# Mixture 0: blocks 0 and 1 picked by TensorE with one-hot products, tables and zeros made earlier, routers' products in two parts

### Which function is being tuned?

```python
# layer 0
x = x + tanh(g_xattn[0]) * attention0(layernorm(x), ctx_1024, ctx_1024, ...)
x = x + tanh(g_ffn[0]) * ffn0(layernorm(x), router_w, gate_w, up_w, down_w)

def ffn0(hidden_states, router_w, gate_w, up_w, down_w):     # E = 8, H = 256, I = 704
    router_logits = jnp.einsum('sbh,eh->sbe', hidden_states, router_w)
    routing_indices = jnp.argmax(router_logits, axis=-1)
    out = jnp.zeros_like(hidden_states)
    for e in range(E):
        mask = (routing_indices == e)[..., None]
        xe = jnp.where(mask, hidden_states, 0.0)
        g = jnp.einsum('sbh,ih->sbi', xe, gate_w[e])
        u = jnp.einsum('sbh,ih->sbi', xe, up_w[e])
        ye = jnp.einsum('sbi,hi->sbh', jax.nn.silu(g) * u, down_w[e])
        out = out + jnp.where(mask, ye, 0.0)
    return out
```

### What does the change do?

- Mixture 0 makes its tables (and zeros, in buffers of their own) on GpSimd in unit 9 of the attention ahead, and SyncE writes the zeros to DRAM then, ahead of the router's weights.
- Blocks 0 and 1 of mixture 0 are no longer loaded from the sorted tensor. VectorE makes, for each tile of 128 tokens, a 128x256 matrix that has a one where a token's place is that column; TensorE sums the products of tokens and these matrices over 16 tiles in one bank, which gives both blocks already transposed. ScalarE copies them out. The one-hot matrices lie in the fourth weight buffer, so the fourth weight load waits for these products.
- TensorE's order in mixture 0: ranks, carried keys, these products, carried values, experts.
- All four first weight loads come ahead of the row loads, which begin at block 2.
- The router's products are issued as tiles 0 to 4, 5 to 12, 13, 14 and 15 in units 33, 34, 35, 36 and 38, and no longer as tiles 0 to 12, 13, 14 and 15 in units 33, 35, 37 and 39. This holds for mixture 1 too.

```diff
@@ -373,6 +373,8 @@
             self.carried, self.late, self.first = [], [], self.projections(0)
         else:
             self.carried = [x for x in self.projections(1) + self.projections(0) if x[1] != "q"]
+            if self.layer == 1:
+                self.carried.sort(key=lambda x: x[1])
             self.late = [x for x in self.projections(2) + self.projections(3) if x[1] == "k" or x[:2] == (2, "v")]
             self.first = [x for x in self.projections(0) if x[1] == "q"]
         at_first = {"k": (0, 1), "v": (1, 2, 3, 3), "q": (4, 5)}
...
@@ -503,9 +505,9 @@
         for x in self.late:
             self.pe_project(x)
-    def carry_pe(self, g):
+    def carry_pe(self, g, kinds="kv"):
         for x in self.carried:
-            if x[0] == g:
+            if x[0] == g and x[1] in kinds:
                 self.pe_project(x)
     def pe(self):
...
@@ -532,8 +534,8 @@
                 self.pe_project(x)
             if u >= 4 and u % 2 == 0 and u // 2 - 2 < B:
                 self.pe_out_project(u // 2 - 2)
-            if u > units and u % 2 == 1:
-                self.ahead.pe_route(u // 2 - 4)
+            if u - units in (1, 2, 3, 4, 6):
+                self.ahead.pe_route({1: 4, 2: 12, 3: 13, 4: 14, 6: 15}[u - units])
...
@@ -1183,6 +1187,13 @@
         self.router = c.high("router", [P, KD, 8])
         if self.shared:
             self.bias8, self.shared_w = c.high("gate_bias", [P, 8]), c.high("shared_w", [P, self.wide])
+        self.at_once = 0 if self.shared else 2
+        if self.at_once:
+            self.ramp, self.step, self.reset = c.high("ramp", [P, B, 8]), c.high("block_step", [P, 8, B]), c.high("reset", [P, 8, B])
+            self.index, self.ones8 = c.high("block_index", [P, self.blocks, 8]), c.high("ones8", [P, 8])
+            self.places = c.high("places_at_once", [P, self.at_once * P])
+            self.zeros = c.high("zeros", [P, 2 * D])
+            self.make_lasting()
         self.ahead_limit = c.limit
         self.router_loaded, self.shared_loaded = c.named("router_loaded", 16), c.named("shared_loaded", 16)
         self.routed, self.logits_kept = c.named(f"router_logits{layer}"), c.named(f"router_logits_kept{layer}")
...
@@ -1190,11 +1201,29 @@
+    def make_lasting(self):
+        self.xs = self.c.dram(f"sorted_x_{self.layer}", [self.blocks * P, D], F32)
+        self.tables_set, self.zeroed = self.c.named("route_tables"), self.c.named("sorted_x_zeroed", 16)
     def ahead_pool(self, u):
-        pass
+        if self.at_once and u == 9:
+            self.pool_tables()
+    def sp_zeros(self):
+        q, blocks = self.c.nc.sync, self.blocks
+        q.wait_ge(*self.tables_set.at(4))
+        half = blocks * P // (2 * P)
+        q.dma_start(self.xs[0:half * 2 * P, :].rearrange("(p n r) d -> p n (r d)", p=P, r=2),
+                    self.zeros[:, None, :].to_broadcast([P, half, 2 * D])).then_inc(*self.zeroed.up())
+        if blocks % 2:
+            q.dma_start(self.xs[half * 2 * P:, :], self.zeros[:, 0:D]).then_inc(*self.zeroed.up())
     def ahead_sp(self):
         c, q = self.c, self.c.nc.sync
+        if self.at_once:
+            self.sp_zeros()
         q.dma_start(self.router, c.d[f"L{self.layer}_router"]).then_inc(*self.router_loaded.up())
         if self.shared:
             q.dma_start(self.bias8, c.d["L1_gate_bias"].to_broadcast([P, 8])).then_inc(*self.router_loaded.up())
...
@@ -1219,27 +1248,30 @@
         self.weights = [t("expert_w", [P, self.wide]) for _ in range(self.nw)]
         block_rows = t("block_rows", [P, self.nr, D])
         self.rows = [block_rows[:, i, :] for i in range(self.nr)]
-        self.zeros = block_rows[:, 0:2, :].rearrange("p r d -> p (r d)")
+        if self.at_once:
+            self.one_at_place = self.weights[self.nw - 1][:, 0:B * 2 * P].rearrange("p (b s) -> p b s", b=B)
         self.cols = [t("block_T", [P, KD, P]) for _ in range(2)]
         self.silu = [t("silu", [P, 2 * P]) for _ in range(2)]
         self.hid = [t("hidden", [P, self.chunks, P]) for _ in range(2)]
         self.youts = [t("block_out", [P, D]) for _ in range(3)]
-        self.xs = c.dram(f"sorted_x_{self.layer}", [blocks * P, D], F32)
         self.ys = c.dram(f"sorted_y_{self.layer}", [blocks * P, D], F32)
-        self.ramp, self.step, self.reset = t("ramp", [P, B, 8]), t("block_step", [P, 8, B]), t("reset", [P, 8, B])
-        self.index = t("block_index", [P, blocks, 8])
+        if not self.at_once:
+            self.zeros = block_rows[:, 0:2, :].rearrange("p r d -> p (r d)")
+            self.ramp, self.step, self.reset = t("ramp", [P, B, 8]), t("block_step", [P, 8, B]), t("reset", [P, 8, B])
+            self.index, self.ones8 = t("block_index", [P, blocks, 8]), t("ones8", [P, 8])
+            self.make_lasting()
         self.logits, self.equal, self.top = t("logits", [P, B, 8]), t("equal", [P, B, 8]), t("top", [P, B])
         self.picks = [t("pick", [P, B, 8]) for _ in range(topk)]
         self.both = t("either_pick", [P, B, 8]) if topk == 2 else self.picks[0]
         self.total, self.upto = t("tile_totals", [P, 8, B]), t("totals_upto", [P, 8, B])
         self.more, self.nblk = t("more", [P, 8, B]), t("nblk", [P, 8])
-        self.end, self.ones8, self.base = t("end_block", [P, 8]), t("ones8", [P, 8]), t("base", [P, 8])
+        self.end, self.base = t("end_block", [P, 8]), t("base", [P, 8])
         self.rank, self.tmp8 = t("rank", [P, B, 8]), t("tmp8", [P, B, 8])
         self.past, self.eid = t("past", [P, blocks, 8]), t("expert_row", [P, blocks])
         self.eid_i = t("expert_row_int", [P, blocks], I32)
         self.pos = [t("pos", [P, B]) for _ in range(topk)]
         self.prob = t("router_prob", [P, B, 8]) if self.shared else None
-        self.tables_set, self.zeroed = sig("route_tables"), sig("sorted_x_zeroed", 16)
+        self.marked, self.at_once_picked = sig("ones_at_places"), sig("blocks_at_once")
         self.prob_made = sig("router_prob")
         self.picked, self.ranked = sig("picks"), sig("ranks")
         self.ids_set, self.pos_set = sig("block_experts"), sig("token_places")
...
@@ -1258,11 +1290,23 @@
     def pe_turn_block(self, i):
         c, t = self.c, self.c.nc.tensor
         o = c.turn((self.layer, "block", i))
-        t.wait_ge(*self.rows_loaded[i % self.nr].at(i // self.nr + 1))
+        t.wait_ge(*self.rows_loaded[i % self.nr].at((i - self.at_once) // self.nr + 1 if i % self.nr >= self.at_once else i // self.nr))
         for k in range(KD):
             mm = c.transpose(c.banks[o][:, k * P:(k + 1) * P], self.rows[i % self.nr][:, k * P:(k + 1) * P])
         mm.then_inc(*self.rows_turned.up())
         c.freed[o] = self.cols_kept.at(i + 1)
+    def pe_blocks_at_once(self):
+        c, t, wide = self.c, self.c.nc.tensor, self.at_once * P
+        o = c.turn((self.layer, "at once"))
+        for b in range(B):
+            t.wait_ge(*self.marked.at(b + 1))
+            for k in range(KD):
+                mm = t.matmul(c.banks[o][:, k * wide:(k + 1) * wide], c.xn[:, b, k * P:(k + 1) * P], self.one_at_place[:, b, :],
+                              start=b == 0 and k == 0, stop=b == B - 1, skip_group_check=True)
+        mm.then_inc(*self.at_once_picked.up())
+        c.freed[o] = self.cols_kept.at(self.at_once)
     def pe_up(self, s):
         c, t, inter = self.c, self.c.nc.tensor, self.inter
...
@@ -1310,15 +1354,18 @@
         c.take(1, 2, 3, 4, 5)
         if not self.shared:
             self.pe_rank()
-            for g in (1, 0):
-                self.behind.carry_pe(g)
+            self.behind.carry_pe(1, "k")
+            self.behind.carry_pe(0, "k")
+            self.pe_blocks_at_once()
+            self.behind.carry_pe(1, "v")
+            self.behind.carry_pe(0, "v")
         for s in range(len(self.steps) + 1):
             if s < len(self.steps):
                 kind, i = self.steps[s]
-                if kind == "routed" and i == 0:
+                if kind == "routed" and i == 0 and not self.at_once:
                     self.pe_turn_block(0)
                 self.pe_up(s)
-                if kind == "routed" and i + 1 < self.blocks:
+                if kind == "routed" and self.at_once <= i + 1 < self.blocks:
                     self.pe_turn_block(i + 1)
             if s >= 1:
                 self.pe_down(s - 1)
...
@@ -1366,8 +1413,9 @@
         else:
             for g in (1, 0):
                 self.behind.carry_act(g)
+            self.act_cols_at_once()
         for s, (kind, i) in enumerate(self.steps):
-            if kind == "routed" and i == 0:
+            if kind == "routed" and i == 0 and not self.at_once:
                 self.act_cols(0)
             for n, gr in enumerate(self.groups):
                 number = s * len(self.groups) + n
...
@@ -1386,9 +1434,16 @@
             self.behind.carry_act(0)
         self.behind.late_act()
+    def act_cols_at_once(self):
+        c, a, n = self.c, self.c.nc.scalar, self.at_once
+        a.wait_ge(*self.at_once_picked.at(1))
```

(50 more changed lines are left out.)

### What did one profiled run look like?

One profiled execution on the slowest core, in us unless ns is written; L12 is line 12 of the kernel. 1 busy time (PEld: TensorE's weight loads), 2 busy tenths in 40 slices (PEclk: granted clock), 3 DMA queues, 4 the chain that ended last, 5 costly groups with the idle time before them and its releaser, 6 DMA issues.

```text
span 2184.6 us, 39079 instructions
## 1 busy us (share of the span) xinstructions
PE 2018.1 (92%) x15561; PEld 1506.7 (69%) x15561; DVE 1194.3 (55%) x2693; ACT 745.4 (34%) x1487; POOL 568.1 (26%) x758
## 2 busy tenths in 40 slices
PE   7998799978999999997998999979999999999798
PEld 3555688844569999983554566758867777676687
DVE  4665122259974222227776777567724545456687
ACT  4442111134321111123444444222234343332674
POOL 2321200056534100016433655400000000000376
PEclk9998899999989999997999999999999999999799
DMA  3002677611106399951101211773200000000000
GB/s 102 2 2 99 255 290 287 235 49 35 39 9 224 134 331 334 331 172 52 59 12 54 82 77 63 266 305 110 85 1 1 1 1 1 1 11 11 1 18 23
DMA packets 64183, 227.37 MB, mean 104 GB/s; under 512 B 13826, under 2 KB 38914, under 8 KB 49027
## 3 DMA queue, kind: packets, MB, share of 16 engines
q1 hardware_dynamic: 59396, 212.29, 27.1%
q0 software_dynamic: 4608, 12.59, 1.8%
HBM read 183.43 MB, written 41.42 MB: 103 GB/s over the span
## 4 chain that ended last, share of the span: by engine, by line
PE 81%; DVE 9%; ACT 4%; issue 3%; POOL 2%; DMA 1%; SPq 0%; DVEq 0%; POOLq 0%; ACTq 0%
PE bank L1288 15%; PE bank L1302 7%; PE bank L917 6%; PE bank L1890 5%; PE bank L1831 5%; PE bank L1778 4%; PE bank L464 4%; PE bank L487 4%; PE bank L138 3%; PE bank L424 3%; PE bank L975 3%; PE bank L910 3%; PE bank L985 3%; PE bank L2324 2%; PE bank L460 2%
## 5 line engine op out<-in xcount | busy, mean ns | idle before, releaser
L1288 PE MATMUL bank<-block_T,expert_w 128*128 128x128 f32 (+1 forms) x2352 | 279.8, 277 | 1.6 <-issue 1.6
L1288 PEld LDWEIGHTS bank<-block_T,expert_w 128*128 128x128 f32 (+1 forms) x2352 | 271.2, 189 | 14.0 <-issue 9.3
L1492 DVE TENSOR_TENSOR hidden<-silu,bank 128x256 f32<-128x256 f32 x202 | 78.6, 390 | 283.4 <-ACT silu L1379 283.4
L155 POOL TENSOR_SCALAR ln_var_eps<-ln_mean_var 128x1 f32<-128x1 f32 x128 | 30.9, 241 | 778.8 <-DVE ln_mean_var L150 778.4
L1379 ACT ACTIVATE silu<-bank 128x256 f32<-128x256 f32 x202 | 72.5, 359 | 403.4 <-PE bank L1288 402.0
L1302 PE MATMUL bank<-expert_w,hidden 128*128 128x256 f32 (+1 forms) x588 | 141.6, 383 | 0.0
L627 DVE TENSOR_REDUCE row_max<-bank 128x4 bf16<-128x512 f32 x192 | 122.7, 680 | 10.4 <-PE bank L446 10.0
L1831 PE MATMUL bank<-x_normed,dispatch 128*128 128x256 f32 x512 | 117.4, 384 | 6.5 <-POOL dispatch L2086 6.5
L749 POOL MEMSET values_of_two_heads<- 128x1024 f32 x4 | 3.7, 947 | 454.1 <-PE bank L1302 454.1
L569 ACT ACTIVATE probsT<-bank 128x512 f32<-128x512 f32 x128 | 69.5, 594 | 150.6 <-PE bank L464 149.8
L1089 DVE RECIPROCAL recips<-bank 128x512 f32<-128x512 f32 x32 | 107.5, 3358 | 20.9 <-PE bank L975 20.9
(11 more groups left out here) (298 smaller groups left out, 4199.6 us busy)
## 6 DMA issues: line engine op xcount, KB each, us to landing
expert_w<-in_L_experts SPq DMA_DIRECT2D x39, 1536.0 KB, 9.0
expert_w<-in_L_experts SPq DMA_DIRECT2D x23, 2176.0 KB, 9.0
combine_exp_rows<-slot_logits SPq DMA_DIRECT2D x16, 1024.0 KB, 3.9
expert_w<-in_expert_w SPq DMA_DIRECT2D x11, 1024.0 KB, 7.8
dispatch<-combine_exp_rows SPq DMA_DIRECT2D x10, 1024.0 KB, 5.5
block_rows<-sorted_x SPq DMA_DIRECT2D x62, 128.0 KB, 8.7
sorted_y<-block_out SPq DMA_DIRECT2D x62, 128.0 KB, 8.9
slot_logits<-combine_exp_rows SPq DMA_DIRECT2D x6, 1024.0 KB, 4.7
```

Of the source, the lines that this page charges most:

```text
L1288: mm = t.matmul(c.banks[o][0:m, at:at + P], w[:, col:col + m], x_in[:, k, :], start=k == 0, stop=k == KD - 1)
L1492: v.tensor_tensor(self.hid[s % 2][0:m, gr[0]:gr[0] + len(gr), :], self.silu[number % 2][0:m, 0:size].rearrange("p (c t) -> p c t", t=P), c ...
```

### How long did it take before?

| | |
|---|---|
| median of 3 runs | 2187.66 us (2186.94 to 2188.73) |
| profiled execution | 2185.82 us, span 2184.6 us |
| TensorE matmul busy | 2018.1 us, 92% of the span |
| VectorE, ScalarE, GpSimd busy | 1194.3, 745.4, 568.1 us |
| mean granted TensorE clock | 0.965 |
| expert weights, mixture 0 | 23 loads of 2176 KB, median of both mixtures' loads 9.0 us to landing |
| a VectorE operation on 128x256 float32 (L1508, L1492) | 425, 390 ns |

### Faster or slower?

Change in run time: -0.18%.

Over 20 runs each, the changed kernel took 2183.1 us (2179.18 to 2187.74) and the kernel before 2186.74 us: ratio 0.9982, 95% interval 0.9976 to 0.9989. That is 3.6 us less, inside the forecast range of 2176 to 2185, and under half of the 8 us that were summed. The forecast gave 0.80 to a time more than 0.2% lower; the median lies just short of that. The forecast of 2180 us was counted from 2187.66 us, the median of three runs; from there the gain would be 4.6 us. The profiled execution took 2183.53 us, span 2182.3 us, against 2184.6 us before.

A forecast was written before the change was run, and what follows sets the result against it. TensorE was taken to set the pace (92% of the span), but to idle before mixture 0's experts; 3.5 + 2 + 0.4 + 2.5, about 8 us less, gave 2180 us, range 2176 to 2185.

The forecast's parts named there:

- the 8 us that were summed: Whole kernel: 3.5 us earlier block 0, 2 us clock, 0.4 us block turn, 2.5 us routers' order; about 8 us less.
- The picking fits into TensorE's idle time: Mixture 0, between keys and values: 64 one-hot records take about 14 us; block 0 starts about 3.5 us earlier, near 239.5.
- GpSimd waits 12.81 us for the zeros after the places are known: Mixture 0, after 214.1 us: GpSimd waits 12.81 us before scattering; the change makes the scatter ready some 4 us earlier.
- No idle time before block 0, so a full clock: Start of mixture 0's experts: TensorE never idles before block 0, where the clock was 0.61; gives back about 2 us.
- 3.5 + 2 + 0.4 us: Mixture 0: block 0 starts 3.5 us earlier, the clock gives back 2 us, one block turn of 0.4 us goes.
- The way to a slower kernel, a picking at half clock: Mixture 0: 64 one-hot records take 28 us, block 0 starts after 252 us; about 2195 us; slower given 0.08.
- The two parts are worth their sum: Mixtures: 3.5 + 2 + 0.4 us from the one-hot products and 2.5 us from the routers' order add to about 8 us.
- Mixture 1 saves 1.7 us too, less a loss: Mixture 1, last normalized tile: split routers' products cover 1.69 us of idle as in mixture 0, less some half-clock loss.
- Nothing changes behind the mixtures: After the mixtures: the summed gain of about 8 us was carried to the kernel's end, with no later loss counted.

The follow-up runs named there:

- The picking alone: The changed kernel with the routers' products in the old order: 2182.16 us against 2188.09 us for the kernel before, ratio 0.996.
- the order alone: The kernel before with only the new order of the routers' products: 2183.92 us against 2188.09 us, ratio 0.9976.

### Why was the prediction right in the mixture and too large in the sum?

The main cause of the measured 3.6 us: mixture 0 became 7.0 and 6.1 us shorter in two traces (266.4 to 259.4 and 260.3 us), as its first expert product no longer waits for zeros, scatter and row load. Part of that was lost again in the attentions behind the mixtures. Behind mixture 1 it was 1.5 us in every trace with the new order of the routers' products, with a granted clock of 0.92 in place of 1.00 from 1024 to 1046 us. Behind mixture 0 the attention became 4.3 us longer in the profiled pair (182.9 to 187.2 us), with a clock of 0.80 in place of 0.90 between 445 and 515 us; but a second trace of the unchanged kernel had 185.7 us at 0.85, so most of these 4.3 us can be the chance of two executions. With products added to keep TensorE at work there, the attention's first part took 35.6 to 35.8 us with and without the change, against 37.5 to 41.0 us without them.

- **The picking fits into TensorE's idle time: right.** About 14 us were forecast and 13.81 us measured; the experts were put at 239.5 us and started at 239.7 us, against 243.03 us before. That agreement is partly luck: the keys ahead of the picking were put at about 4 us and took 5.42, the values behind it at 7.5 and took 7.06, and the places came 0.7 us earlier through the routers' new order, which the sum counts apart. With the picking and the old order the experts started at 240.84 us, in a trace that ran 0.67 us late before the change acts. VectorE's one-hot matrices were sized at 0.4 us each and took 4.89 us for 16, done at 218.2 us, before the picking began.
- **GpSimd waits 12.81 us for the zeros after the places are known: misread.** Those 12.81 us are all of GpSimd's idle time since its last table at 205.0 us. Behind the places, known at 214.1 us, the scatter waited 3.8 us, to 217.85 us. In the changed kernel it starts at 213.67 us.
- **No idle time before block 0, so a full clock: right.** The first 96 records of the experts took 11.16 us, 5.58 us for each 48, where the first 48 took 7.66 us before: 2.1 us less, and about 2 us had been forecast. In all five traces with the picking the clock was 1.00 from 230 to 250 us; in the five without it it was 0.57 to 0.74. From the first router's product to the end of the experts' products mixture 0 saved 7.0 us in the profiled pair; the forecast was 3.5 + 2 + 0.4 us, and some 1.2 us for the routers' order. The way to a slower kernel, a picking at half clock, did not happen: the clock was 1.00 all through it.
- **The two parts are worth their sum: not so.** The routers' order was sized at 1.7 us a mixture, with some loss. Alone it saved 5.3 us in mixture 0, and 4.2 us of the kernel (2183.92 against 2188.09 us). It moves the last output projection ahead of 32 records, from 7.3 to 2.5 us after the first of the routers' products, and GpSimd's tables and zeros waited for that projection: the scatter then started at 214.43 and not at 217.85 us, on the places and not on the zeros. The picking alone saved 6.0 us in the mixture. Both lift the same wait, so together they saved 6.1 to 7.0 us. What the order still saves beside the picking should be its way from first router's product to logits, which went from 14.40 to 13.12 us, 1.3 us of the forecast 1.7; against the picking alone the two traces show 1.0 and 0.1 us in the mixture. The whole kernel (ratios 0.9982 and 0.9952 in two sessions) is not shown to be faster than with the picking alone (0.9960 in a session of its own). Nor is it shown how much of the picking's 6.0 us comes from the zeros that are written early with it: of the 5.3 us of the order alone some 4.0 us (5.3 less 1.3, an estimate) came from the earlier scatter, so early zeros by themselves might bring as much. No run tried them.
- **Mixture 1 saves 1.7 us too, less a loss: too large.** It became 0.5 us shorter (346.6 to 346.1 us in both traces). The idle 1.69 us did go, but the last tile's products now wait 0.47 us for ScalarE's copy, and from first router's product to logits the time went from 17.04 to 16.02 us, 1.0 us less. The other 0.5 us is lost behind the logits; where was not found. The half clock did not cost it: all the 52 records ahead took 10.10 us before and 3.35 + 6.83 us after.
- **Nothing changes behind the mixtures: the step that failed.** The sum carried the gain unchanged to the end. The attention behind mixture 0 took 182.9 and 185.7 us in two traces of the kernel before and 185.1 to 187.2 us in four of kernels that hold all or a part of the change, 1.6 us more on average, which is less than the 2.8 us between the two traces of the unchanged kernel and so not shown to be an effect of the change. The attention behind mixture 1 took 171.8 to 172.0 us with the old order of the routers' products and 173.3 to 173.6 us with the new one: 1.5 us more in all three traces that have it, in which the granted clock between 1024 and 1046 us was 0.92 and not 1.00. By what way the order of those products moves the clock so far behind them was not found. The stretch behind that is 0.9 us shorter in the same three, which gives part back. Of the mean saving of 6.6 us in mixture 0 and 0.5 us in mixture 1 about 5 us are left by these traces, against the 8 us that were summed.

How much is left differs from session to session. Timed again in another session, the changed kernel took 2180.08 us against 2188.14 us, ratio 0.9952 [0.9938, 0.9966], an interval that does not meet that of the first session (0.9976 to 0.9989), with a mean granted clock of 0.9694 over its 5 runs, against 0.9677 over the 20 runs of the first session. Within those 20 runs the fastest (2179.18 us) had 0.969 and the slowest (2187.74 us) 0.965. What fixes the share of one session was not found.

The Trainium skill, on the page "TensorE: Matmul & The Clock Gate", section "What's actually happening", says that the monitor behind the clock runs freely and is not reset when a kernel starts, so that the point at which the clock changes varies from one run of a kernel to the next. The two traces of the kernel before agree with that, here in the middle of a kernel: the clock between 445 and 515 us was 0.90 in one and 0.85 in the other, and the first part of the attention there was 37.5 and 39.2 us long.

### What carries over to other kernels?

Add a gain up to the next stretch in which TensorE is often idle, and then look at the granted clock there: a chain of short products with waits between them can give back microseconds that an earlier part won, and another execution of the same program may not. One pair of traces is no measure of a 3 us effect behind the change; a second trace of the unchanged kernel moved the same stretch by 2.8 us (182.9 to 185.7 us). Where two edits lift one wait, time each alone before crediting either: here the reordering alone brought 4.2 us, and the picking alone 5.9 us, and the two do not add up.

### What had not been expected of the hardware

- One program, two executions: the attention of layer 1 took 182.9 and 185.7 us, with a granted clock of 0.90 and 0.85 between 445 and 515 us.
- Products that nobody reads can shorten a chain: with them the first part of the attention of layer 1, 37.5 to 41.0 us long without them, took 35.6 to 35.8 us. Over that whole attention they brought nothing in the kernel before (186.2 and 184.9 us, against 182.9 and 185.7), and some 2 us in the changed one (183.2 and 184.7 us, against 187.2 and 185.1).
- TensorE's clock fell while the engine was busy all the time: in the kernel before, during 52 records of 128x8 in a row, it was 0.99 from 192 to 196 us and 0.50 from 196 to 200 us.
- A one-hot comparison of 128x256 float32 took 4.89 us for 16, 0.31 us each, where the normalization of the same size (L163) takes 0.41 us in the same trace.
